# The last unit's down products from split values, and two banks for its gates

## The diff under test

Only the last unit changes. The down products of its pairs 0 to 9 are made of three float32r products each (high by high, low by high, high by low) in place of one float32 product, still in halves of 256 columns. ScalarE makes the high part of the down weights in three pieces (pairs 0 to 2, 3 to 5, 6 to 9) and of each pair's `hidden`, and VectorE the low parts. The split hidden values, in a ring of three, and the third piece of weights lie where the gate and up weights of pairs that are done lay. Pairs 10 to 15 stay as they were. The gates of the last unit alternate between two banks, so that the gate of pair p waits for silu of pair p - 2.

```diff
--- before.py
+++ after.py
@@ -65,6 +65,10 @@
     RING = 8
     AHEAD = 2
     AT_ONCE = 3
+    DOWN_PIECES = ((0, 3), (3, 6), (6, 10))
+    DOWN_OWN, SPLIT = 6, 10
+    DOWN_AT, HIDDEN_RING = 6, 3
+    PIECE_AT = {(0, True): 0, (1, True): 1, (-8, False): 2}
     EARLY, LATE = range(PAIRS // 2), range(-PAIRS // 2, 0)
     GU_TURNS, DOWN_TURNS = PAIRS // 2, PAIRS // 4
     TURNS = GU_TURNS + DOWN_TURNS
@@ -110,6 +114,20 @@
         cls_bias_sb = sb("cls_bias_sb", [P, EXPERTS])
         gu_hi, gu_lo = (sb(n, [P, PAIRS, 2, P], F32R) for n in ("gu_hi", "gu_lo"))
         down_t = sb("down_t", [P, PAIRS, P])
+
+
+        down_high, down_low = (sb(n, [P, DOWN_OWN * P], F32R) for n in ("down_high", "down_low"))
+
+        def split_down(store, gu, first, end):
+
+            at = 2 * DOWN_AT + first - DOWN_OWN
+            tiles_of = gu[:].rearrange("p a s m -> p (a s m)")
+            return store[:, first * P:end * P] if end <= DOWN_OWN else tiles_of[:, at * P:(at + end - first) * P]
+
+        def split_hidden(gu, p):
+
+            return gu[:, 2 * (p % HIDDEN_RING):2 * (p % HIDDEN_RING) + 2].rearrange("p a s m -> p (a s m)")
+
 
 
         x_sb = sb("x_sb", [P, TILES, P])
@@ -214,6 +232,8 @@
             "route_t_ready"))
         route_out = sem("route_out")
         x1_less_ready = sem("x1_less_ready")
+        down_hi_ready, down_lo_ready, hidden_hi_ready, hidden_lo_ready = map(sem, (
+            "down_hi_ready", "down_lo_ready", "hidden_hi_ready", "hidden_lo_ready"))
         route_in = [sem(f"route_in_{r}") for r in range(RING)]
         gate_done, up_done, silu_ready, gated_ready, hidden_ready, down_done = map(sem, (
             "gate_done", "up_done", "silu_ready", "gated_ready", "hidden_ready", "down_done"))
@@ -280,7 +300,7 @@
         def gate_bank(e, p):
 
             if e == LAST:
-                return gate_ps[:]
+                return (gate_ps, work_a)[p % 2][:]
             return {5: work_a[:], 7: score_ps[:, 0]}.get(p, gate_ps[:])
 
         def value_banks(a):
@@ -675,6 +695,23 @@
                 at_least(act, gated_ready, n - 1)
                 act.activation(silu_sb[:, p % 2, :], gate_bank(e, p), ACT.Silu).then_inc(silu_ready, 1)
 
+            def high_down(i):
+
+                first, end = DOWN_PIECES[i]
+                if end > DOWN_OWN:
+                    act.wait_ge(up_done, LAST * PAIRS + DOWN_AT + 2)
+                act.activation(split_down(down_high, gu_hi, first, end), down_t[:, first:end, :].rearrange("p a m -> p (a m)"),
+                               ACT.Copy).then_inc(down_hi_ready, 1)
+
+            def high_hidden(p):
+
+                act.wait_ge(hidden_ready, LAST * PAIRS + p + 1)
+                if p < HIDDEN_RING:
+                    act.wait_ge(up_done, LAST * PAIRS + 2 * p + 2)
+                else:
+                    act.wait_ge(down_done, LAST * PAIRS + p + 1 - HIDDEN_RING)
+                act.activation(split_hidden(gu_hi, p), hidden[:, p % HB, :], ACT.Copy).then_inc(hidden_hi_ready, 1)
+
             def take_y(e, a):
                 if e == LAST:
                     act.wait_ge(y_half_done, 1)
@@ -724,6 +761,12 @@
                             e, p = pair_of(slot, late, early)
                             if e is not None:
                                 silu(e, p)
+                            if LAST in (late, early) and (slot, early == LAST) in PIECE_AT:
+                                high_down(PIECE_AT[slot, early == LAST])
+                        if phase == 2:
+                            e, p = pair_of(slot - 3, late, early)
+                            if e == LAST and 0 <= p < SPLIT:
+                                high_hidden(p)
                             if b is not None and slot == (-1 if late is not None else -3):
                                 high_x2(b)
                         if front is not None and at == ACT_AT["first_norm"]:
@@ -919,6 +962,19 @@
                 dve.tensor_tensor(gated[:, n % GB, :], silu_sb[:, p % 2, :], up_ps[p % 2][:],
                                   ALU.mult).then_inc(gated_ready, 1)
 
+            def low_down(i):
+
+                dve.wait_ge(down_hi_ready, i + 1)
+                first, end = DOWN_PIECES[i]
+                dve.tensor_tensor(split_down(down_low, gu_lo, first, end), down_t[:, first:end, :].rearrange("p a m -> p (a m)"),
+                                  split_down(down_high, gu_hi, first, end).bitcast(F32), ALU.subtract).then_inc(down_lo_ready, 1)
+
+            def low_hidden(p):
+
+                dve.wait_ge(hidden_hi_ready, p + 1)
+                dve.tensor_tensor(split_hidden(gu_lo, p), hidden[:, p % HB, :], split_hidden(gu_hi, p).bitcast(F32),
+                                  ALU.subtract).then_inc(hidden_lo_ready, 1)
+
             def tail_statistics(e):
                 turned_y, turned_last = (w[:].rearrange("p (j h) -> p j h", j=TILES) for w in (work_b, work_a))
                 dve.wait_ge(y_turned, e + 1)
@@ -979,6 +1035,12 @@
                             e, p = pair_of(slot, late, early)
                             if e is not None:
                                 gate_up(e, p)
+                            if LAST in (late, early) and (slot, early == LAST) in PIECE_AT:
+                                low_down(PIECE_AT[slot, early == LAST])
+                        if phase == 2:
+                            e, p = pair_of(slot - 3, late, early)
+                            if e == LAST and 0 <= p < SPLIT:
+                                low_hidden(p)
                             if b is not None and slot == (-1 if late is not None else -3):
                                 low_x2(b)
                         if b is not None:
@@ -1210,18 +1272,20 @@
                     last = pe.transpose(score_ps[0:ROUTED, 0, P * j:P * (j + 1)], r_weight[:, j, 0:ROUTED], ident)
                 last.then_inc(route_turned, 1)
 
-            def three_products(ps, w_hi, w_lo, a_hi, a_lo, start, stop):
-
-                pe.matmul(ps, w_hi, a_hi, start=start, stop=False)
-                pe.matmul(ps, w_lo, a_hi, start=False, stop=False)
-                return pe.matmul(ps, w_hi, a_lo, start=False, stop=stop)
+            def three_products(ps, w_hi, w_lo, a_hi, a_lo, start, stop, **kinds):
+
+                pe.matmul(ps, w_hi, a_hi, start=start, stop=False, **kinds)
+                pe.matmul(ps, w_lo, a_hi, start=False, stop=False, **kinds)
+                return pe.matmul(ps, w_hi, a_lo, start=False, stop=stop, **kinds)
 
             def gate_and_up(e, p):
                 n = e * PAIRS + p
                 if p == 0:
                     pe.wait_ge(x2_hi_ready, e + 1)
                     pe.wait_ge(x2_lo_ready, e + 1)
-                if e < LAST and p in (5, 7):
+                if e == LAST and p > 0:
+                    pe.wait_ge(silu_ready, n - 1)
+                elif e < LAST and p in (5, 7):
                     if p == 7:
                         pe.wait_ge(shifted_ready, 2 * NSTAGE * (e + 2))
                 else:
@@ -1235,6 +1299,12 @@
             def last_down(p, half):
 
                 cols = slice(half * HT * P, (half + 1) * HT * P)
+                if p < SPLIT:
+                    first, end = [piece for piece in DOWN_PIECES if piece[0] <= p < piece[1]][0]
+                    rows = slice((p - first) * P, (p - first + 1) * P)
+                    w_hi, w_lo = (split_down(store, gu, first, end)[:, rows] for store, gu in ((down_high, gu_hi), (down_low, gu_lo)))
+                    return three_products((y_ps, y_second)[half][:, cols], w_hi, w_lo, split_hidden(gu_hi, p)[:, cols],
+                                          split_hidden(gu_lo, p)[:, cols], p == 0, False, skip_group_check=True)
                 return pe.matmul((y_ps, y_second)[half][:, cols], down_t[:, p, :], hidden[:, p % HB, cols],
                                  start=(p == 0), stop=(p == PAIRS - 1), skip_group_check=True)
 
@@ -1242,7 +1312,11 @@
                 n = e * PAIRS + p
                 if e == LAST:
                     if p < PAIRS - HB:
-                        pe.wait_ge(hidden_ready, n + 1)
+                        if p < SPLIT:
+                            pe.wait_ge(hidden_lo_ready, p + 1)
+                            pe.wait_ge(down_lo_ready, sum(p >= first for first, _ in DOWN_PIECES))
+                        else:
+                            pe.wait_ge(hidden_ready, n + 1)
                         if p == 0:
                             pe.wait_ge(y_t_ready, e)
                         last_down(p, 0)
```

## What the kernel has to compute

```python
def attn(x):        # 16 heads of 8, window +-16; x is 4 x 512 x 128
    ...
x = x + layernorm(attn(layernorm(x)))          # per sequence
def ffn(x):         # 32 routed experts, 8 zero experts, top 6
    ...             # w: softmax scores of the chosen, times 2.5
    out = x * zero_w
    for Wgu, Wd, we in experts:                # 128 -> 2 x 64 -> 128
        gate, up = split(x @ Wgu.T)
        out = out + we[:, None] * (silu(gate) * up @ Wd.T)
    return out
x = x + layernorm(ffn(x))
```

## Baseline

| | before |
|---|---|
| median of 3 executions | 262.8 us |
| profiled execution, time / span | 262.18 / 260.4 us |
| mean granted TensorE clock | 0.994 |
| PE busy | 239.0 us, 92% |
| DVE busy | 183.6 us, 71% |
| ACT busy | 131.8 us, 51% |
| POOL busy | 126.8 us, 49% |
| PE busy in 221.6 to 236.0 / 236.0 to 249.0 | 13.49 of 14.40 / 13.00 of 13.00 us |

### Profiler output for the unedited kernel

How to read it: one execution, slowest core, us unless ns; L and a number is a source line. 1 busy time by engine, 2 the same in 40 slices (tenths; PEclk the granted TensorE clock), 3 DMA queues, 4 the chain that set the end, 5 groups by cost and what they waited for, 6 DMA issues and landing times.

```text
span 260.4 us, 6105 instructions
## 1 busy us (share of the span) xinstructions
PE 239.0 (92%) x2323; PEld 160.9 (62%) x2323; DVE 183.6 (71%) x482; ACT 131.8 (51%) x213; POOL 126.8 (49%) x141
## 2 busy tenths in 40 slices
PE   5999789978999999999988999999999979998990
PEld 2456558545676666566756675666675656877870
DVE  6278977789986738999976479999855753343316
ACT  2376537454773596249627774199244733233220
POOL 4341801104644784273357863623666438568552
PEclk9999999999999999999999999999999999999997
DMA  6951494115650604342567133433662016624101
GB/s 137 215 91 24 103 194 99 27 33 130 212 187 6 198 5 101 117 107 67 150 177 209 35 75 94 135 74 96 182 181 85 3 38 197 208 94 125 36 0 42
DMA packets 39023, 27.93 MB, mean 107 GB/s; under 512 B 17706, under 2 KB 30546, under 8 KB 38994
## 3 DMA queue, kind: packets, MB, share of 16 engines
q1 hardware_dynamic: 38418, 27.22, 39.5%
q0 software_dynamic: 144, 0.26, 0.6%
q10 hardware_dynamic: 432, 0.07, 0.2%
HBM read 22.72 MB, written 1.31 MB: 92 GB/s over the span
## 4 chain that ended last, share of the span: by engine, by line
PE 52%; SPq 15%; DVE 13%; ACT 5%; POOL 5%; issue 5%; DMA 3%; DVEq 0%; POOLq 0%; ACTq 0%
PE y_ps L1261 9%; SPq L338 8%; SPq L356 4%; PE y_ps L1055 3%; PE gate_ps L1215 3%; PE gate_ps L1216 3%; PE gate_ps L1217 3%; SPq L330 3%; PE score_ps L1055 3%; PE score_ps L1238 2%; DVE pair_sb L919 2%; PE y_ps L1238 2%; PE work_b L1170 2%; DMA route_wide<-route_dram 2%; PE work_a L1170 2%
## 5 line engine op out<-in xcount | busy, mean ns | idle before, releaser
L478 POOL TENSOR_TENSOR pair_sb<-pair_sb,route_wide 128x512 f32<-128x512 f32 x64 | 81.8, 1285 | 80.0 <-DMA route_wide<-route_dram 36.0
L676 ACT ACTIVATE pair_sb<-gate_ps 128x512 f32<-128x512 f32 x58 | 34.6, 596 | 62.3 <-PE gate_ps L1217 61.9
L1261 PE MATMUL y_ps<-pair_sb,down_t 128*128 128x512 f32 x96 | 50.7, 609 | 0.0
L1215 PE MATMUL gate_ps<-x_hi,gu_hi 128*128 128x512 f32 x58 | 37.7, 651 | 1.3 <-ACT pair_sb L676 0.9
L919 DVE TENSOR_TENSOR pair_sb<-pair_sb,up_even 128x512 f32<-128x512 f32 x32 | 21.9, 683 | 22.9 <-ACT pair_sb L676 13.0
L919 DVE TENSOR_TENSOR pair_sb<-pair_sb,up_odd 128x512 f32<-128x512 f32 x32 | 21.9, 684 | 22.1 <-ACT pair_sb L676 10.1
L1216 PE MATMUL gate_ps<-x_hi,gu_lo 128*128 128x512 f32 x58 | 22.9, 395 | 0.0
L1217 PE MATMUL gate_ps<-x_lo,gu_hi 128*128 128x512 f32 x58 | 22.9, 394 | 0.0
L846 DVE STREAM_TRANSPOSE probs_t<-probs 128x1024 f32<-128x1024 f32 x16 | 19.1, 1225 | 0.4 <-ACT probs L642 0.4
L1215 PEld LDWEIGHTS gate_ps<-x_hi,gu_hi 128*128 128x128 f32 x58 | 11.0, 190 | 12.3 <-issue 10.0
L835 DVE TENSOR_REDUCE row_max<-score_ps 128x8 f32<-128x512 f32 x28 | 17.9, 680 | 0.7 <-PE score_ps L1112 0.7
(11 more groups left out here) (239 smaller groups left out, 479.2 us busy)
## 6 DMA issues: line engine op xcount, KB each, us to landing
route_wide<-route_dram SPq DMA_DIRECT2D x128, 128.0 KB, 3.0
qk_parts<-qk_split SPq DMA_DIRECT2D x36, 68.0 KB, 2.1
heads_out<-in_L_attn_x SPq DMA_DIRECT2D x4, 256.0 KB, 3.3
pair_sb<-in_L_ffn_gate_up_proj SPq DMA_DIRECT2D x4, 256.0 KB, 5.4
route_wide<-in_L_ffn_gate_up_proj SPq DMA_DIRECT2D x4, 256.0 KB, 4.4
v_own<-v_rows SPq DMA_DIRECT2D x48, 18.0 KB, 1.9
x_sb<-in_L_attn_x SPq DMA_DIRECT2D x3, 256.0 KB, 3.7
out<-tail_sb SPq DMA_DIRECT2D x3, 256.0 KB, 2.4
```

The costliest lines, as they stand in the source:

```text
L478: pool.tensor_tensor(hidden[:, p % HB, :], gated[:, n % GB, :], route_wide[:, n % RING, :], ALU.mult).then_inc(hidden_ready, 1)
L676: act.activation(silu_sb[:, p % 2, :], gate_bank(e, p), ACT.Silu).then_inc(silu_ready, 1)
L1215: pe.matmul(ps, w_hi, a_hi, start=start, stop=False)
L1261: pe.matmul(y_ps[:], down_t[:, p, :], hidden[:, p % HB, :], start=(p == 0), stop=(p == PAIRS - 1)).then_inc(down_done, 1)
```

## Measured

The edit cost 2.6% of the run time.

| | before | after |
|---|---|---|
| median of 4 executions each | 262.9 us | 269.12 us (268.1 to 271.47) |
| ratio, 95% interval | | 1.0265 [1.021, 1.032] |
| profiled execution, time / span | 262.18 / 260.4 us | 268.52 / 266.7 us |
| mean granted TensorE clock | 0.994 | 0.982 |

The account below looks back on a forecast made before the run. The prediction took TensorE to bound the last unit: down 6 starts 0.3 us later, then pairs 6 to 9 save 0.44 us, so 262.8 + 0.3 - 0.4 = 262.7 us, with a range of 261.2 to 264.0.

Parts of the forecast that it names:

- that only the last unit changes: Whole kernel: the prediction counted gains and losses in the last unit alone, and none for the units before it.
- The cost of a split down: Last unit, pairs 0 to 9: six float32r products at 0.125 us, 0.75 instead of 0.86 us a pair, saving 0.11 us.
- the forecast's way to a slower kernel: Last unit's split downs: unhidden weight loads make each product 0.19 us, giving 265.6 us; chance of over 1% slower 0.13.
- the wait would move from pair 10's gate (gate 10) to pair 6's down product (down 6): Last unit: the second bank frees gate 10, about 1 us, but down 6 then waits for hidden 6's low part.
- the forecast one: Last unit, path to down 6: normalising ends about 235.3, silu 9 at 235.9, low part of hidden 6 at about 237.3.
- 0.3 was forecast: Last unit: down 6 starts 0.3 us later than before, as it waits for the low part of hidden 6.
- the forecast had the scale late: Last unit, VectorE: low part of hidden 4 stands ahead of the previous unit's statistics, so the scale comes late.
- The forecast 0.5 us: Last unit: normalising of the unit before ends at about 235.3 instead of 234.8.
- the forecast gave 0.44 us back: Last unit behind down 6: pairs 6 to 9 save 4 x 0.11 = 0.44 us, and nothing else changes to the end.

## Review

### Why the prediction was wrong

It forecast 262.7 us, within a range of 261.2 to 264.0; the measured median was 269.12 us.

**The step that failed was the first: that only the last unit changes.** The prediction put all that comes before the last unit at nothing. It followed the new products and read the `if phase == 2:` of the diff as a place for new calls. That line also took over two old calls, the ones that split x2 (a unit's input, which all its gates read) into a high and a low part, and did so for all four units. On VectorE the low part of x2 fell behind four multiplications of the queries, 2.67 us, and the first gates of the second and third unit started 2.59 us late each; those of the first unit started 1.1 us late. **This moved split of x2 is the main cause of the slowdown:** moved alone in the kernel before, it makes 2.01% [1.2, 2.83]; the kernel after with only this undone takes 262.5 us beside 261.88 us, ratio 1.0032 [0.9995, 1.0069]. The clock belongs to the same cause: it fell to 1.2 GHz for 3.4 us behind the late starts of the first and third unit, with the move alone too, and in none of the profiled kernels without it before the last 5 us. How much of the loss is the clock's and how much the late starts' own, the runs don't separate.

**The cost of a split down was a little too high.** Forecast were 0.125 us for a float32r product of 256 columns, between half of 0.23 us and a weight load each 0.135 us; measured were 0.12 us, as the chain of waits below shows, so a pair's down costs 0.71 instead of 0.86 us and saves 0.15, not 0.11 us. That weight loads would make a product take 0.19 us, the forecast's way to a slower kernel, didn't come.

**That the wait would move from pair 10's gate (gate 10) to pair 6's down product (down 6) was right, but not why the work ahead of it came late.** Chain of waits of the kernel after, to the down product of pair 6 and past it (start us, us that it adds, what):

```profile
238.52 0.77 POOL y_part L510
...
239.99 1.02 ACT tail_sb L595 x3
...
241.15 0.58 ACT pair_sb L696
...
241.76 0.58 DVE pair_sb L962
...
242.36 0.79 DVE gu_lo L975
...
243.20 0.38 PE y_ps L1277
243.58 0.12 PE y_ps L1278
243.70 0.12 PE y_ps L1279
243.82 0.12 PE score_ps L1277
...
245.56 0.11 PE y_ps L1277
```

The path from the scale on is the forecast one: scale, normalising, silu 9, gated 9, low part of hidden 6, down 6. Down 6 started 26.93 us after the low part of its unit's x2 (x_lo) and before 26.48 us, 0.45 us later where 0.3 was forecast. But the forecast had the scale late because the low part of hidden 4 stands ahead of the statistics. The statistics weren't late. Their last operation, `y_neg`, and what follows on GpSimd, first before, then after:

```profile
231.30 0.16 DVE L800 TENSOR_SCALAR y_neg<-y_moments 128x4 f32<-128x4 f32 x1
232.62 0.20 POOL L490 TENSOR_TENSOR y_part<-y_neg,y_rstd 128x4 f32<-128x4 f32 x1
...
237.19 0.16 DVE L843 TENSOR_SCALAR y_neg<-y_moments 128x4 f32<-128x4 f32 x1
238.52 0.76 POOL L510 TENSOR_TENSOR y_part<-y_neg,y_rstd 128x4 f32<-128x4 f32 x1
238.53 0.68 DVE L975 TENSOR_TENSOR gu_lo<-pair_sb,gu_hi 128x512 fp32r<-128x512 f32 x1
```

`y_neg` came 20.96 us after x_lo before and 20.92 us after. `y_part` took 0.56 us longer, beside the low part of hidden 5, and normalising ended 0.5 us later, at 24.97 instead of 24.45 us after x_lo. The forecast 0.5 us was right by luck. In a kernel with three products for pairs 0 to 5 alone, and x2 split in its old place, `y_part` met only the last 0.1 us of such a subtraction and took 0.20 us.

In that kernel (260.24 us, beside 262.39 us before) the path to down 6 is cut, and from x_lo of the last unit to the end it takes 48.21 us instead of 50.44; before it was 50.03 us. PE's waits for low parts in the last unit of the kernel after:

```profile
PE y_ps L1277 <- DVE gu_lo L975: 2.3, 3, 1.5
```

They stand ahead of the downs of pairs 5, 6 and 8. Counted from start to start of the products they cost 3.1 us: a listed wait begins only at the modelled end of the product before, and the first product behind each takes 0.1 us longer than its like. So the whole gain of the change was lost here: with only the two gate banks changed the stretch took 48.84 us, ten cheaper pairs take 1.5 us off that, and 3.1 us of late starts make it 50.44.

**Behind down 6 the forecast gave 0.44 us back, and nearly nothing came.** From down 6 to the end it took 23.51 us, before 23.55 us. The missing term is VectorE and GpSimd holding each other up. Timeline of the kernel after:

```profile
244.25 6.41 POOL L498 TENSOR_TENSOR pair_sb<-pair_sb,route_wide 128x512 f32<-128x512 f32 x4
...
246.26 1.54 DVE L975 TENSOR_TENSOR gu_lo<-pair_sb,gu_hi 128x512 fp32r<-128x512 f32 x1
...
247.85 0.39 PE L1277 MATMUL y_ps<-gu_hi 128*128 128x256 f32 x1 [0.17 <-DVE gu_lo L975]
```

The low part of a hidden pair took 1.54 us here, beside GpSimd's multiplications, though the same operation took 0.68 us for pair 5, and down 8 waited for it. At 0.68 us it would have ended at 246.94 us, ahead of 247.5 us, where down 8 would have started without a wait. That the overlap is the cause is read from the traces; no run took it away alone.

### What to carry to other kernels

Read a diff by the block in which each old line stands after it, not by its new lines alone: two unmarked calls that changed their `if` cost some fourteen times what the marked change did in the last unit (5.93 and 0.41 us between the traces). On an engine that works in order, compare the sequence of operations on each engine first, where a critical operand (here x_lo) stands in it, before costing anything new. And when extra work is handed to helper engines to make TensorE's cheaper, do it only for the stretch in which they have room: with x2 split in its old place, six pairs with the two gate banks gained 1.8 us, and ten lost it.

### What the runs showed of the hardware beyond what was expected

- VectorE's subtraction of two SBUF tensors and GpSimd's multiplication hold each other up. With ten split pairs, and x2 split in its old place, GpSimd's multiplication took 1508 ns on average in the last unit, in the kernel before with only the gate banks changed 1291 ns, and VectorE's subtraction 929 ns on average where its shortest took 0.68 us:

```profile
L498 POOL TENSOR_TENSOR pair_sb<-pair_sb,route_wide 128x512 f32<-128x512 f32 x17 | 25.4, 1508 | 9.7 <-DMA route_wide<-route_dram 3.4 <-DVE pair_sb L962 2.4 <-PE score_ps L1308 1.9
```

```profile
L478 POOL TENSOR_TENSOR pair_sb<-pair_sb,route_wide 128x512 f32<-128x512 f32 x17 | 21.7, 1291 | 12.6 <-PE score_ps L1240 7.3 <-DMA route_wide<-route_dram 3.4 <-PE y_ps L1263 1.9
```

  (Groups of instructions on GpSimd, first the ten pairs, then only the banks changed: count, busy us, mean ns, idle before.) Even a tiny operation was hit: `y_part`, 128 x 4, took 0.76 us beside such a subtraction and 0.20 us before, and it stands on the path to down 6. The Trainium skill (SBUF — State Buffer, Who interferes with whom) says that a VectorE instruction with two inputs in SBUF contends with a GpSimd instruction that reads SBUF, and that one with at most one SBUF input, outside the two-port modes, does not. The traces agree: VectorE's `gated`, with one input in PSUM, stayed at 0.69 us beside GpSimd.
- A float32r product of 256 columns takes 0.12 us behind another and one of 512 columns 0.23 us, so two halves cost almost nothing more than the whole; a plain float32 product of 256 columns takes 0.43 us.
- An idle TensorE of 1.46 us ahead of the first unit was followed by half the clock, one of 2.59 us ahead of the second wasn't, and one of 2.59 us ahead of the third was, in the kernel after and with the move alone alike. In which of these starts the clock falls isn't explained by the length of the wait alone, and stays open.
